# Graph attention on one core: edge weights of the third stage through PSUM, and a forward scan in place in PSUM

## The chip, the cores and the metric

The kernel runs on one core of a Trainium2 chip. The metric is the device time of one launch in microseconds (us), as a median of several runs; lower is better.

## The reference, cut to what matters

Two graph layers and two expert layers (each token goes to its two best experts), each added to a residual. The graph has N = 3125 nodes of width 256 and 53125 edges sorted by target node. Three times the kernel makes a softmax over the incoming edges of each node and adds up the weighted rows of the source nodes: twice in the first graph layer (4 heads, then 1), once in the second (8 heads, with dot products).

```python
def gat_layer(h, W, a_src, a_dst, src, dst, concat):          # edge stages 1 and 2
    hp = (h @ W.T).reshape(n, nh, nf)
    e = (hp[src] * a_src).sum(-1) + (hp[dst] * a_dst).sum(-1)
    e = jnp.where(e > 0, e, NEG_SLOPE * e)
    e_max = jax.ops.segment_max(e, dst, num_segments=n)
    ex = jnp.exp(e - e_max[dst])
    ...
def _L1_gnn_ref(h, src, dst, W_qkv, b_qkv, W_out, b_out):      # edge stage 3
    ...
    score = jnp.einsum('ehd,ehd->eh', q[dst], k[src]) * SCALE
    mx = jax.ops.segment_max(score, dst, num_segments=n)
    ex = jnp.exp(score - mx[dst])
    denom = jax.ops.segment_sum(ex, dst, num_segments=n)
    attn = ex / denom[dst]
    msg = attn[:, :, None] * v[src]
    h_new = jax.ops.segment_sum(msg, dst, num_segments=n)
```

## The kernel before

`edges` is called three times, one stage after the other, and works through 48 batches of 10 tiles with 125 edges each. Per batch GpSimd issues ten indirect gathers (one per tile) that bring the source rows into `rowbuf`, of which there are three. VectorE makes the scores, two scans along the edges give each edge a running maximum (one forward into `fw`, one backward into `mx`), ScalarE takes the exponentials, VectorE scales the gathered rows by them (L950), and TensorE adds the rows up per node with one-hot matrices into `p_z`. A gather into a row buffer waits until TensorE has read the batch that was there before; VectorE starts a batch when its ten gathers have landed. In the first two stages (`dots` false) the exponentials are written twice, into `rowbuf` beside the rows and into PSUM (`p_ex`), and L950 reads those in PSUM; in the third (`dots` true) they are written into `rowbuf` alone and L950 reads them there. VectorE executes in the order of its program, and so do the others.

Of the kernel before, what the change touches and what calls it, by code (L numbers as in the profile page):

```python
# [19 lines left out]
F32 = mybir.dt.float32  # L20
# [5 lines left out]
N, D, E = 3125, 256, 53125  # L26
W = 125
# [3 lines left out]
S = 2  # L31
TE = S * W
# [10 lines left out]
FAR = -3.0e38  # L43
# [18 lines left out]
def build(nc, t):  # L62
    with ExitStack() as top:
        def sb(name, shape, dt=F32, stack=top):
            return stack.enter_context(nc.sbuf_tensor(name, shape, dt))
# [3 lines left out]
        def sem(name):  # L69
            sems[-1].append(nc.alloc_semaphore(name=name))  # L70
            return sems[-1][-1]
# [24 lines left out]
        v, a, g = nc.vector, nc.scalar, nc.gpsimd  # L96
# [478 lines left out]
        def edges(l, acc, scale):  # L575

            H, RW, dots = ATT[l]["H"], D + 2 * ATT[l]["H"], l == 2
            V0 = D if dots else 0
            GW = V0 + RW
            GH = GG * H  # L580
# [11 lines left out]
            name = f"e{l}_"  # L592
            with phase() as ph:
                rowbuf = [sb(f"{name}rowbuf{k}", [128, G, GW], F32, ph) for k in range(K)]
                idx = [sb(f"{name}idx{k}", [128, G], I32, ph) for k in range(K)]
                codet = [sb(f"{name}codet{k}", [W, G * W], F32, ph) for k in range(K)]
                gates = [sb(f"{name}gates{k}", [GH, TE + 1], F32, ph) for k in range(K)]
# [2 lines left out]
                prod = sb(f"{name}prod", [W, GG, 2 * D], F32, ph) if dots else sb(f"{name}prod", [W, G * H], F32, ph)  # L600
                sc = sb(f"{name}sc", [W, S, GH], F32, ph)
                df = sb(f"{name}df", [W, S, GH], F32, ph)
                fw = sb(f"{name}fw", [GH, TE], F32, ph)
                mx = sb(f"{name}mx", [GH, TE], F32, ph)
                p_all = ph.enter_context(nc.psum_tensor(name + "p_q", [W, NG * 512], F32))
                p_q = [p_all[:, k * 512:(k + 1) * 512] for k in range(NG)]
                p_z = [ph.enter_context(nc.psum_tensor(f"{name}p_z{k}", [W + 1, 512], F32)) for k in range(NZ)]
                p_turn = ph.enter_context(nc.psum_tensor(f"{name}p_turn", [128, 512], F32))
                p_sc, p_m = p_turn[0:GH, 0:TE], p_turn[0:W, TE:TE + S * GH]
                p_ex = None if dots else p_turn[0:W, TE + S * GH:TE + 2 * S * GH].rearrange("p (q h) -> p q h", h=H)  # L610
                p_iota = None if dots else ph.enter_context(nc.psum_tensor(name + "p_iota", [128, 512], F32))
                s_iota = sem(name + "iota")
                s_ld = [sem(f"{name}ld{k}") for k in range(K)]
# [17 lines left out]
                s_w = sem(name + "w")  # L631
                s_wv = sem(name + "wv")
# [52 lines left out]
                def _(act):  # L685
# [23 lines left out]
                    def weigh(n, k):  # L709
                        act.wait_ge(s_df, n + 1)  # L710
                        power = df[:].rearrange("p s (g h) -> p g s h", h=H)
                        into = [rowbuf[k][0:W, :, V0 + D:V0 + D + H]]
                        if not dots:
                            act.wait_ge(s_wv, n * 2)
                            into.append(p_ex)
                        for ex in into:
                            a.activation(ex.rearrange("p (g s) h -> p g s h", s=S), power,  # L717
                                         ACT.Exp, scale=scale).then_inc(s_w, 1)
# [63 lines left out]
                def _(pe):  # L782
# [45 lines left out]
                    def batch(n, k, r, ahead=True):  # L828

                        if dots:  # L830
                            wins = windows_of(mybir.EngineType.PE, n + 1) if ahead else None
                            turn_scores(n)
                        if ahead and dots:
                            spread(n + 1, (k + 1) % K, turn=n, wins=wins)
                        elif ahead:
                            spread(n + 1, (k + 1) % K)
                        elif dots:
                            turn_maxima(n)
                        pe.wait_ge(s_hot, n * G + G)
                        for g in range(GG + 1):  # L840
                            if ahead and g == TURNS[0]:
                                turn_scores(n + 1)
                            if ahead and g == TURNS[1]:
                                turn_maxima(n + 1)
                            if g in (0, GG // 2):
                                pe.wait_ge(s_wv, n * 2 + (1 + (g > 0)))
                            if g < GG:
                                pe.wait_ge(s_zb, n * GG + (g + 1))
                                if not dots:
                                    pe.wait_ge(s_acc, n * GG + (g + 1 + KZ * GG - NZ))  # L850
                                for q in range(S * g, S * g + S):
                                    mm(p_z[g % NZ][:, 0:RW], hot[k][:, q, :], rowbuf[k][0:W, q, V0:V0 + RW],
                                       start=q == S * g, stop=q == S * g + S - 1).then_inc(s_z, 1)
# [9 lines left out]
                def _(dve):  # L863
                    dve.sem_inc(s_mul, NG)
                    dve.sem_inc(s_sc, 1)
                    dve.sem_inc(s_red, 1)
                    dve.sem_inc(s_mx, K)
                    v.memset(acc[:], 0.0).then_inc(s_acc, KZ * GG)

                    def one_hot(n, k, q):  # L870
# [32 lines left out]
                    def batch(n, k, r, wins=None, ahead=True, count=G):  # L903

                        def add_before(lo, hi):
                            if wins is not None:
                                for q in range(lo, hi):
                                    add_up(n - 1, (k - 1) % K, q, wins, ahead)

                        dve.wait_ge(s_rows[k], r * (16 * G) + 16 * count)  # L910
                        if dots:
                            multiply(n, k, 0)
                            multiply(n, k, 1)
                            score(n, 0, s_red)
                            score(n, 1, s_sc)
                        else:
                            dve.wait_ge(s_q, n + (1 + K))
                            v.tensor_tensor(prod[:].rearrange("p (s g h) -> p s g h", s=S, h=H),
                                            rowbuf[k][0:W, :, D:D + H].rearrange("p (g s) h -> p s g h", s=S),
                                            p_q[0][:, 0:G * H].rearrange("p (s g h) -> p s g h", s=S, h=H),  # L920
                                            ALU.add).then_inc(s_mul, 1)
                            dve.wait_ge(s_mul, n + 2)
                            v.scalar_tensor_tensor(out=sc[:].rearrange("p s c -> p (s c)"),  # L923
                                                   in0=prod[:], scalar=0.2, in1=prod[:],
                                                   op0=ALU.mult, op1=ALU.max).then_inc(s_sc, 1)
                        add_before(DONE[0], DONE[1])
                        dve.wait_ge(s_tsc, n + 1)
                        dve.wait_ge(s_ld[k], r * 32 + 32)

                        v.tensor_tensor_scan(out=fw[:], data0=gates[k][:, 0:TE], data1=p_sc, initial=FAR,  # L930
                                             op0=ALU.add, op1=ALU.max).then_inc(s_fw, 1)
                        add_before(DONE[1], DONE[2])
                        dve.wait_ge(s_fw, n + 1)
                        v.tensor_tensor_scan(out=mx[:, ::-1], data0=gates[k][:, 1:TE + 1][:, ::-1],
                                             data1=fw[:, ::-1], initial=FAR,
                                             op0=ALU.add, op1=ALU.max).then_inc(s_mx, 1)
                        add_before(DONE[2], DONE[3])
                        dve.wait_ge(s_tm, n + 1)
                        v.tensor_tensor(rowbuf[k][0:W, :, V0 + D + H:V0 + RW].rearrange("p (g s) h -> p s g h", s=S),
                                        p_m.rearrange("p (s g h) -> p s g h", s=S, h=H),  # L940
                                        first[:, :, bass.ds(n * GG, GG)].unsqueeze(3).to_broadcast([W, S, GG, H]),
                                        ALU.mult)
                        v.tensor_tensor(df[:].rearrange("p s c -> p (s c)"), sc[:].rearrange("p s c -> p (s c)"), p_m,
                                        ALU.subtract).then_inc(s_df, 1)
                        add_before(DONE[3], DONE[4])
                        dve.wait_ge(s_w, n + 1 if dots else n * 2 + 2)
                        for part in (slice(0, S * (GG // 2)), slice(S * (GG // 2), G)):
                            rows = rowbuf[k][0:W, part, V0:V0 + D].rearrange("p q (h d) -> p q h d", h=H)
                            weight = rowbuf[k][0:W, part, V0 + D:V0 + D + H] if dots else p_ex[:, part, :]
                            v.tensor_tensor(rows, rows, weight.unsqueeze(3).to_broadcast(  # L950
                                [W, part.stop - part.start, H, D // H]), ALU.mult).then_inc(s_wv, 1)
                        add_before(DONE[4], GG)
# [1265 lines left out]
```

## Time and profile before

| | |
|---|---|
| time, median of 3 runs | 3251.41 us (3245.01 to 3269.31) |
| profiled execution | 3246.53 us, span 3244.8 us |
| TensorE busy | 2587.5 us (80%) |
| VectorE busy | 2002.9 us (62%) |
| GpSimd busy | 1755.0 us (54%) |
| ScalarE busy | 1288.1 us (40%) |

The profile records one execution. Its span is the stretch from the first to the last instruction; the busy times are of one engine over the whole span and so mix stages of different kinds. The three edge stages run one after the other, so what a batch of one stage gains or loses counts 48 times in the span. A row of a group names line, engine and operation, output <- inputs, shapes and count, then busy time and mean duration, then the idle time of that engine ahead of these instructions and what ended it.

### The profile page before, as it was taken

Reading aid. Unit: us, or ns where it says so; the run is one execution under the profiler, and the core shown is the slowest. Engines: PE = TensorE matmul, PEld = TensorE weight load, DVE = VectorE, ACT = ScalarE, POOL = GpSimd, SP = SyncE. Lnnn points to the kernel's source line nnn. Section 1 sums busy time; section 2 is a strip of 40 time slices with the busy share of each in tenths; the row PEclk is TensorE's granted clock in tenths of the full one; section 3 lists DMA queues with packets and bytes.
Section 4 is the critical chain, followed back from the end, with each engine's and each line's share of the span. In section 5 each row is a group of like instructions: output and inputs, shape, how many; then the busy total and the mean of one; then the engine's idle time right before and its main releaser. Section 6 shows DMA issues by size and latency. Waiting matters only on the chain. (4 is left out here: it accounts for less than half of the span.)

```text
span 3244.8 us, 53877 instructions
## 1 busy us (share of the span) xinstructions
PE 2587.5 (80%) x12400; PEld 2104.3 (65%) x12401; DVE 2002.9 (62%) x4425; ACT 1288.1 (40%) x2956; POOL 1755.0 (54%) x1712
## 2 busy tenths in 40 slices
PE   4688888886887888866999367888888877699996
PEld 3466666665665666655999145666666656699996
DVE  4677777665776676775333748888888885422221
ACT  3333333323343333332223126656666644133332
POOL 0677777732777777700454017777777723133332
PEclk9667767777777777775999688888888886699998
DMA  5566666633666666505666447888888701756554
GB/s 99 161 155 161 153 160 156 156 77 108 157 154 158 149 156 154 146 10 180 204 212 196 116 126 234 234 233 232 230 236 233 233 16 44 247 180 185 185 182 126
DMA packets 216031, 529.98 MB, mean 163 GB/s; under 512 B 67602, under 2 KB 109075, under 8 KB 207693
## 3 DMA queue, kind: packets, MB, share of 16 engines
q0 software_dynamic: 100512, 281.90, 34.8%
q1 hardware_dynamic: 112765, 245.49, 23.8%
q10 hardware_dynamic: 2688, 1.82, 0.2%
q8 instruction: 27, 0.44, 0.1%
q14 instruction: 39, 0.32, 0.0%
HBM read 489.21 MB, written 43.06 MB: 164 GB/s over the span
## 5 line engine op out<-in xcount | busy, mean ns | idle before, releaser
L677 POOL DMA_INDIRECT e_rowbuf<-row_tab,e_idx x1422 | 1433.3, 1008 | 715.9 <-issue 329.8
L135 PE MATMUL e_p_z<-e_rowbuf,e_hot 125*126 125x264 f32 (+2 forms) x2880 | 922.3, 476 | 26.5 <-DVE e_rowbuf L950 20.1
L135 PEld LDWEIGHTS e_p_z<-e_rowbuf,e_hot 125*126 125x126 f32 x2880 | 643.4, 234 | 180.2 <-issue 44.5
L750 ACT ACTIVATE e_zb<-e_p_z 30x264 f32<-30x264 f32 (+1 forms) x480 | 174.7, 379 | 513.5 <-PE e_p_z L135 510.5
L1873 ACT ACTIVATE x_ht<-x_p_h,x_pack 128x128 f32<-128x128 f32 x704 | 201.2, 368 | 437.0 <-PE x_p_h L135 437.0
L135 PEld LDWEIGHTS x_p_h<-x_xt,x_pack 128*128 128x128 f32 x2816 | 338.1, 194 | 6.0
L135 PE MATMUL x_p_h<-x_xt,x_pack 128*128 128x128 f32 x2816 | 338.5, 277 | 0.0
L135 PE MATMUL x_p_y<-x_w,x_ht 128*128 x1408 | 323.4, 379 | 0.0
L135 PE MATMUL e_p_q<-z,e_codet 125*125 x960 | 304.7, 478 | 20.7 <-ACT e_codet L695 20.7
L135 PEld LDWEIGHTS e_p_q<-dwin,e_codet 125*125 125x125 f32 x1920 | 265.2, 222 | 77.7 <-issue 74.5
L135 PE MATMUL e_p_q<-dwin,e_codet 125*125 x1920 | 266.5, 271 | 49.4 <-issue 26.6
L879 DVE TENSOR_TENSOR acc<-acc,e_p_z 126x264 f32 (+1 forms) x480 | 199.4, 416 | 140.6 <-ACT e_zb L750 125.3
L871 DVE TENSOR_SCALAR e_hot<-e_p_iota,mcode 125x126 f32<-125x126 f32 x960 | 283.5, 339 | 0.0
L135 PEld LDWEIGHTS x_p_y<-x_w,x_ht 128*128 128x128 f32 x1408 | 258.3, 190 | 30.2
L950 DVE TENSOR_TENSOR e_rowbuf<-e_rowbuf,e_p_turn 125x1024 f32<-125x1024 f32 x192 | 276.2, 1481 | 0.8 <-ACT e_p_turn L717 0.8
L135 PEld LDWEIGHTS e_p_q<-z,e_codet 125*125 125x125 f32 x960 | 220.6, 239 | 72.1 <-issue 22.2
L817 PE MATMUL e_p_turn<-ident,e_sc 125*20 125x125 f32 (+2 forms) x288 | 71.7, 343 | 237.1 <-DVE e_sc L923 143.5
L693 ACT ACTIVATE e_codet<-e_codet,iota_neg 125x1250 f32<-125x1250 f32 x144 | 191.9, 1333 | 135.7 <-DMA e_codet<-code_tab 84.6
L1793 POOL DMA_INDIRECT sum_tab<-x_yb,x_home x56 | 89.4, 1596 | 256.8 <-DVE x_yb L1909 253.9
L817 PEld LDWEIGHTS e_p_turn<-ident,e_sc 125*20 125x20 f32 (+2 forms) x288 | 22.3, 101 | 304.8 <-issue 301.8
L695 ACT ACTIVATE e_codet<-e_codet,ones 125x1250 f32<-125x1250 f32 x144 | 192.7, 1338 | 4.7
L1907 DVE TENSOR_TENSOR x_yt<-x_p_y,x_b 128x256 f32<-128x256 f32 x120 | 51.0, 425 | 230.2 <-PE x_p_y L135 230.2
(350 smaller groups left out, 3094.2 us busy)
## 6 DMA issues: line engine op xcount, KB each, us to landing
e_codet<-code_tab SPq DMA_DIRECT2D x144, 610.4 KB
x_pack<-in_pack SPq DMA_DIRECT2D x56, 1030.0 KB, 5.1
x_pack<-in_pack SPq DMA_DIRECT2D x64, 516.0 KB, 3.5
e_rowbuf<-row_tab,e_idx POOLq DMA_INDIRECT x1422, 5.6
x_w<-in_w SPq DMA_DIRECT2D x16, 512.0 KB, 7.8
x_w<-in_w SPq DMA_DIRECT2D x8, 1024.0 KB, 11.9
x_got<-y_tab SPq DMA_DIRECT2D x10, 560.0 KB
row_tab<-kv SPq DMA_DIRECT2D x5, 1120.0 KB
```

Source lines behind the costliest of these rows:

```text
L135: return nc.tensor.matmul(*args, **kw)
L677: g.indirect_dma_start(out=rowbuf[k][:, q, 0:ATT[l]["ROW"]], out_offset=None, in_=row_tab[l], in_offset=bass.IndirectOffsetOnAxis(ap=idx[k ...
L693: a.activation(codet[k][:], codet[k][:], ACT.Abs, bias=iota_neg[0:W, :]).then_inc(s_far, 1)
L695: a.activation(codet[k][:], codet[k][:], ACT.Relu, scale=-1.0, bias=ones[0:W, 0:1]).then_inc(s_codet, 1)
L750: a.activation(zb[k][96:W + 1, g, :], p_z[g % NZ][96:W + 1, 0:RW], ACT.Copy).then_inc(s_zb, 1)
L817: last = nc.tensor.transpose(p_sc[:, k * W:(k + 1) * W], sc[:, k, :], ident[0:W, 0:W])
L871: v.tensor_scalar(hot[k][:, q, :], p_iota[0:W, 0:W + 1], mcode[:, q % S, bass.ds(n * GG + q // S, 1)], None, ALU.is_equal).then_inc(s_hot, 1)
L879: v.tensor_tensor(into, into, zb[k % KZ][:, g, :] if dots else p_z[g % NZ][:, 0:RW], ALU.add).then_inc(s_acc, 1)
L950: v.tensor_tensor(rows, rows, weight.unsqueeze(3).to_broadcast([W, part.stop - part.start, H, D // H]), ALU.mult).then_inc(s_wv, 1)
L1793: g.indirect_dma_start(out=sum_tab, in_=yb[k][:], in_offset=None, out_offset=bass.IndirectOffsetOnAxis(ap=home[:, b:b + 1], axis=0), compu ...
L1873: a.activation(ht[k % 2][:, j, :], p_h[k % 2][:, j, :], ACT.Relu if f == 0 else ACT.Gelu, bias=pack[k][:, cf["ob"] + j:cf["ob"] + j + 1]). ...
L1907: v.tensor_tensor(yt[k % 2][:], p_y[k % 2][:, 0:D], bias, ALU.add).then_inc(s_yt, 1)
```

## The change

In the third stage the exponentials are now written twice as well, first into `p_ex` in PSUM and then into `rowbuf`, and L950 reads its weights from `p_ex`. TensorE waits for the second write ahead of a batch's first `p_z` product. In all three stages the forward scan writes over the scores in PSUM (`p_sc`) instead of into `fw` in SBUF, and the backward scan reads them from there; `fw` is gone.

```diff
-                fw = sb(f"{name}fw", [GH, TE], F32, ph)
...
-                p_ex = None if dots else p_turn[0:W, TE + S * GH:TE + 2 * S * GH].rearrange("p (q h) -> p q h", h=H)
+                p_ex = p_turn[0:W, TE + S * GH:TE + 2 * S * GH].rearrange("p (q h) -> p q h", h=H)
...
                         into = [rowbuf[k][0:W, :, V0 + D:V0 + D + H]]
-                        if not dots:
+                        if dots:
+                            act.wait_ge(s_wv, n * 2 + 2)
+                            into.insert(0, p_ex)
+                        else:
                             act.wait_ge(s_wv, n * 2)
                             into.append(p_ex)
...
-                                pe.wait_ge(s_wv, n * 2 + (1 + (g > 0)))
+                                pe.wait_ge(s_wv, n * 2 + (1 + (g > 0) + (2 if dots else 0)))
+                            if dots and g == 0:
+                                pe.wait_ge(s_w, n * 2 + 2)
...
+                    if dots:
+                        dve.sem_inc(s_wv, 2)
...
-                        v.tensor_tensor_scan(out=fw[:], data0=gates[k][:, 0:TE], data1=p_sc, initial=FAR,
+                        v.tensor_tensor_scan(out=p_sc, data0=gates[k][:, 0:TE], data1=p_sc, initial=FAR,
                                              op0=ALU.add, op1=ALU.max).then_inc(s_fw, 1)
...
                         v.tensor_tensor_scan(out=mx[:, ::-1], data0=gates[k][:, 1:TE + 1][:, ::-1],
-                                             data1=fw[:, ::-1], initial=FAR,
+                                             data1=p_sc[:, ::-1], initial=FAR,
                                              op0=ALU.add, op1=ALU.max).then_inc(s_mx, 1)
...
-                        dve.wait_ge(s_w, n + 1 if dots else n * 2 + 2)
+                        dve.wait_ge(s_w, n * 2 + (1 if dots else 2))
                         for part in (slice(0, S * (GG // 2)), slice(S * (GG // 2), G)):
                             rows = rowbuf[k][0:W, part, V0:V0 + D].rearrange("p q (h d) -> p q h d", h=H)
-                            weight = rowbuf[k][0:W, part, V0 + D:V0 + D + H] if dots else p_ex[:, part, :]
+                            weight = p_ex[:, part, :]
                             v.tensor_tensor(rows, rows, weight.unsqueeze(3).to_broadcast(
                                 [W, part.stop - part.start, H, D // H]), ALU.mult).then_inc(s_wv, 1)
```

## Rows read from the trace of the kernel before

**Rows 1.** Groups of instructions by shape, third stage, from 2100 to 2500 us.
```profile
L677 POOL DMA_INDIRECT e_rowbuf<-row_tab,e_idx x283 | 315.5, 1115 | 86.3 <-issue 70.4 <-PE e_p_z L135 14.6 <-DMA e_gates<-gate_tab 1.2
...
L950 DVE TENSOR_TENSOR e_rowbuf<-e_rowbuf 125x1536 f32<-125x1536 f32 x29 | 50.9, 1756 | 0.0
...
L890 DVE TENSOR_TENSOR e_prod<-e_rowbuf,e_p_q 125x1024 f32<-125x1024 f32 x28 | 34.2, 1222 | 43.0 <-DMA e_rowbuf<-row_tab,e_idx 39.2 <-PE e_p_q L135 3.8
```

**Rows 2.** Timeline of one batch there: start, duration, engine, instruction, idle before.
```profile
2311.11 2.89 DVE L950 TENSOR_TENSOR e_rowbuf<-e_rowbuf 125x1024 f32<-125x1024 f32 x2
2311.19 1.97 POOL L677 DMA_INDIRECT e_rowbuf<-row_tab,e_idx  x1 [0.30 <-issue]
...
2313.46 1.36 POOL L677 DMA_INDIRECT e_rowbuf<-row_tab,e_idx  x1 [0.30 <-issue]
```

**Rows 3.** Groups of instructions by shape, an earlier edge stage, from 300 to 700 us.
```profile
L677 POOL DMA_INDIRECT e_rowbuf<-row_tab,e_idx x307 | 295.1, 961 | 93.6 <-issue 69.5 <-PE e_p_z L135 23.5 <-DMA e_gates<-gate_tab 0.6
...
L950 DVE TENSOR_TENSOR e_rowbuf<-e_rowbuf,e_p_turn 125x1536 f32<-125x1536 f32 x32 | 56.0, 1749 | 0.0
```

## The prediction

> In the third stage GpSimd sets the pace: in 400 us its 283 gathers take 315.5 us, and nearly all the rest is its own issue gap, so one gather costs 400/283 = 1.413 us and a batch 14.1 us. VectorE waits for landed rows, 39.2 us over 28 batches or 1.4 us per batch [rows 1]. The scaling itself gains nothing from PSUM: 1756 ns with its weights in SBUF against 1749 ns in PSUM [rows 1, 3].
>
> What the change removes is a collision. While the scaling runs with all its operands in SBUF, gathers stretch to 1.97 and 1.36 us [rows 2]. In the earlier stage, where the scaling reads its weights from PSUM, a gather's mean is 961 ns against 1115 [rows 1, 3]. There 307 gathers fit into 400 us, 1.303 us each [rows 3]. If the third stage reaches that pace, it saves 0.11 us on each of its 474 gathers, about 52 us. VectorE's slack of 1.4 us per batch covers the 1.1 us that this asks, but little more, so the next bound, the chain through VectorE and TensorE, lies close behind; I take off a few us for it. The second exponential goes to ScalarE behind the one that VectorE waits for, off the path. The scan in place moves some traffic off SBUF in all stages, but gathers in the earlier stage are at 961 ns already [rows 3], so I count nothing for it.
>
> The strongest way to the other side: the stretch comes from something else that stays, and the extra exponential and tighter waits add some 0.25 us to each of 48 batches, which gives 3264 us.
>
> I expect 3204 us, with a range from 3185 to 3238, and chances of 0.80 for faster by over 1%, 0.17 for within 1%, and 0.03 for slower by over 1%.

## The result and the profile after

The changed kernel takes 3223.91 us (median of 14 runs, 3211.0 to 3250.14) against 3247.83 us before (median of 14 runs): a ratio of 0.9925 with a 95% interval of 0.9907 to 0.9943, so about 24 us, or 0.75%, less.

| | before | after |
|---|---|---|
| time, median | 3247.83 us | 3223.91 us |
| profiled execution, span | 3246.53 us, 3244.8 us | 3213.89 us, 3212.1 us |
| GpSimd busy | 1755.0 us | 1693.3 us |
| VectorE busy | 2002.9 us | 2004.9 us |
| first to last gather, edge stage 1 | 598.5 us | 594.6 us |
| first to last gather, edge stage 2 | 599.2 us | 594.8 us |
| first to last gather, edge stage 3 | 669.1 us | 636.8 us |

The profiled execution of the changed kernel is one of its quicker ones. Its span is 32.7 us shorter than the one before. The third stage, from its first to its last gather, gave 32.3 us, the two earlier stages 3.9 and 4.4 us, and outside the three stages 7.9 us were lost; no run shows whether the change causes that loss.

The groups by shape of the changed kernel, third stage, from 2100 to 2500 us (L676 is the gather, L956 the scaling, L896 the multiply that opens a batch):

```profile
L676 POOL DMA_INDIRECT e_rowbuf<-row_tab,e_idx x299 | 295.8, 989 | 104.8 <-issue 77.0 <-PE e_p_z L135 16.6 <-DMA e_gates<-gate_tab 11.2
...
L956 DVE TENSOR_TENSOR e_rowbuf<-e_rowbuf,e_p_turn 125x1536 f32<-125x1536 f32 x30 | 52.4, 1746 | 0.0
...
L956 DVE TENSOR_TENSOR e_rowbuf<-e_rowbuf,e_p_turn 125x1024 f32<-125x1024 f32 x30 | 36.6, 1221 | 1.5
L896 DVE TENSOR_TENSOR e_prod<-e_rowbuf,e_p_q 125x1024 f32<-125x1024 f32 x30 | 36.6, 1219 | 20.0 <-DMA e_rowbuf<-row_tab,e_idx 12.1 <-PE e_p_q L135 6.1 <-issue 1.7
```

Against [rows 1], 299 gathers fit into the same 400 us instead of 283, and their mean fell from 1115 to 989 ns. The scaling's own time is as it was (1746 against 1756 ns). GpSimd's waits for tables (`e_gates`: the tables of a batch, its index list among them) rose from 1.2 to 11.2 us, and VectorE's wait for rows fell from 39.2 to 12.1 us.

The timeline of the changed kernel there, columns as in [rows 2]:

```profile
2303.28 2.88 DVE L956 TENSOR_TENSOR e_rowbuf<-e_rowbuf,e_p_turn 125x1024 f32<-125x1024 f32 x2
...
2303.64 0.95 POOL L676 DMA_INDIRECT e_rowbuf<-row_tab,e_idx  x1 [0.30 <-issue]
...
2304.90 0.95 POOL L676 DMA_INDIRECT e_rowbuf<-row_tab,e_idx  x1 [0.30 <-issue]
...
2313.74 0.41 DVE L885 TENSOR_TENSOR acc2x<-acc2x,e_zb 126x272 f32 x1
2313.79 1.20 POOL L676 DMA_INDIRECT e_rowbuf<-row_tab,e_idx  x1 [0.30 <-issue]
```

Under the scaling the gathers now take 0.95 us, where [rows 2] had 1.97 and 1.36. What is still stretched (1.20 us) stands beside the add-up L885, the instruction that adds a batch's sums per node to the running sums. In the third stage it reads two SBUF tiles; in the earlier stages one of its inputs lies in PSUM (`p_z`). The same add-up in the kernel before (L879), first in an earlier stage from 300 to 700 us, then in the third from 2100 to 2500 us:

```profile
L879 DVE TENSOR_TENSOR acc<-acc,e_p_z 126x264 f32 x161 | 67.4, 419 | 50.4 <-ACT e_zb L750 45.6 <-issue 2.2
...
L879 DVE TENSOR_TENSOR acc2x<-acc2x,e_zb 126x272 f32 x140 | 59.4, 425 | 4.0
```

What the third stage's gathers take above the undisturbed 0.953 us can be sorted by the VectorE instruction that ended 0.82 to 0.83 us ahead of the gather's end (worked out from the single gathers of the two traces). Before, 53.1 us in 84 gathers go with the scaling and 17.2 us in 66 with the add-up. After, none go with the scaling and 16.9 us in 62 with the add-up.

The gathers of the whole third stage, before, as one group (the first wait for tables is the one ahead of the stage, 139.4 us long):

```profile
L677 POOL DMA_INDIRECT e_rowbuf<-row_tab,e_idx x474 | 522.0, 1101 | 287.5 <-DMA e_gates<-gate_tab 144.8 <-issue 119.2 <-PE e_p_z L135 23.5
```

and after (the wait ahead of the stage is 139.9 us):

```profile
L676 POOL DMA_INDIRECT e_rowbuf<-row_tab,e_idx x474 | 468.6, 989 | 309.0 <-DMA e_gates<-gate_tab 157.4 <-issue 122.1 <-PE e_p_z L135 29.5
```

These two rows are a ledger of GpSimd's time in the stage. The gathers themselves became 522.0 − 468.6 = 53.4 us shorter. Inside the stage GpSimd waited 17.5 us for tables (157.4 − 139.9) instead of 5.4 (144.8 − 139.4), 6.0 us more for row buffers that TensorE had not read yet, and 2.9 us more in issue gaps. 53.4 − 12.1 − 6.0 − 2.9 = 32.4, the 32.3 us by which the stage is shorter.

### The profile page after: what moved, and what is told of

Its sections match the earlier page's. It is cut to its first block and busy times, and to the rows that moved or that the text cites. A ratio compares the mean times of both kernels' runs of the same rounds, so it can differ in the third digit from the quotient of the medians.

```text
span 3212.1 us, 54067 instructions
## 1 busy us (share of the span) xinstructions
PE 2585.6 (80%) x12400; PEld 2106.1 (66%) x12401; DVE 2004.9 (62%) x4425; ACT 1292.0 (40%) x3004; POOL 1693.3 (53%) x1712
## 5 line engine op out<-in xcount | busy, mean ns | idle before, releaser
L676 POOL DMA_INDIRECT e_rowbuf<-row_tab,e_idx x1422 | 1371.6, 965 | 738.2 <-issue 325.7
L135 PE MATMUL e_p_z<-e_rowbuf,e_hot 125*126 125x264 f32 (+2 forms) x2880 | 931.8, 480 | 28.3 <-DVE e_rowbuf L956 24.2
L956 DVE TENSOR_TENSOR e_rowbuf<-e_rowbuf,e_p_turn 125x1024 f32<-125x1024 f32 (+1 forms) x288 | 414.4, 1480 | 7.1 <-ACT e_p_turn L719 4.9
L135 PE MATMUL e_p_q<-z,e_codet 125*125 x960 | 290.8, 461 | 20.2 <-ACT e_codet L694 20.2
L885 DVE TENSOR_TENSOR acc<-acc,e_p_z 126x264 f32 (+1 forms) x480 | 200.1, 417 | 145.6 <-ACT e_zb L752 128.8
L135 PEld LDWEIGHTS e_p_q<-z,e_codet 125*125 125x125 f32 x960 | 212.1, 230 | 69.7 <-issue 25.8
```

The costliest lines, as they stand in the source:

```text
L135: return nc.tensor.matmul(*args, **kw)
L676: g.indirect_dma_start(out=rowbuf[k][:, q, 0:ATT[l]["ROW"]], out_offset=None, in_=row_tab[l], in_offset=bass.IndirectOffsetOnAxis(ap=idx[k ...
L885: v.tensor_tensor(into, into, zb[k % KZ][:, g, :] if dots else p_z[g % NZ][:, 0:RW], ALU.add).then_inc(s_acc, 1)
```

## Experiments

### The weights through PSUM alone

The change without the scan in place: `fw` in SBUF is put back.

```diff
-                        v.tensor_tensor_scan(out=p_sc, data0=gates[k][:, 0:TE], data1=p_sc, initial=FAR,
+                        v.tensor_tensor_scan(out=fw[:], data0=gates[k][:, 0:TE], data1=p_sc, initial=FAR,
...
-                                             data1=p_sc[:, ::-1], initial=FAR,
+                                             data1=fw[:, ::-1], initial=FAR,
```

> The third stage's weights go through PSUM as in the change, but the forward scan writes to SBUF as before. Theory 1 (the gain is the collision between gathers and the all-SBUF scaling of the third stage): the gathers' mean in the third stage falls from 1101 ns to about 1000 (989 with the whole change), the stretch from its first to its last gather from 669 to about 640 us, the two earlier stages stay at 961 ns and 599 us; the kernel is 16 to 28 us faster than before. Rival (the scan is what cleared the way for gathers): the third stage's gathers stay above 1070 ns and the kernel gains less than 8 us.

Measured: 3227.88 us against 3247.12, ratio 0.9934 (0.9918 to 0.9951). The third stage's gathers, as above (139.2 us of the wait for tables are ahead of the stage):

```profile
L677 POOL DMA_INDIRECT e_rowbuf<-row_tab,e_idx x474 | 471.3, 994 | 324.7 <-DMA e_gates<-gate_tab 173.9 <-issue 124.2 <-PE e_p_z L135 26.6
```

The gathers fell to 994 ns as theory 1 has it, 50.7 us less in sum. The first-to-last stretch in the profiled execution was 655.9 us, not 640: GpSimd waited 34.7 us for tables (173.9 − 139.2), 29.3 more than before, and so only 13.2 of the 50.7 us reached the stage. That execution took 3239.75 us, the other three 3222.73 to 3230.6. The kernel's gain of 19 us is inside the 16 to 28 expected; the rival is out.

### The scan in place alone

The kernel before with the change's two scans (`fw` is gone), and nothing else of the change.

> The forward scan writes over the scores in PSUM in all stages; the third stage's weights stay in SBUF and there is no second write of the exponentials. Theory 1: the backward scan no longer reads two SBUF tiles, so the two earlier stages gain about 4 us each (gathers from 961 to 952 ns, longest below 1000), and the third stage's gathers stay above 1070 ns; in all 5 to 14 us faster than before. Rival (the scan carries the gain): third-stage gathers near 1000 ns and over 20 us gained.

Measured: 3234.89 us against 3247.12, ratio 0.9965 (0.9954 to 0.9976), 12 us less. The gathers of the first stage (columns: shortest, median and longest in ns, start of first and last), before:

```profile
L677 POOL DMA_INDIRECT e_rowbuf<-row_tab,e_idx x474: 949/953/1384, 88.3 to 686.8; - x158
```

and with the scan alone:

```profile
L676 POOL DMA_INDIRECT e_rowbuf<-row_tab,e_idx x474: 949/953/973, 88.1 to 682.9; - x158
```

and those of the third stage with the scan alone:

```profile
L676 POOL DMA_INDIRECT e_rowbuf<-row_tab,e_idx x474 | 513.9, 1084 | 288.5 <-DMA e_gates<-gate_tab 147.1 <-issue 117.6 <-PE e_p_z L135 23.8
```

The longest gather of the first stage went from 1384 to 973 ns; the stage's stretch became 598.5 − 594.8 = 3.7 us shorter, the second's 4.5 us (599.2 to 594.7). As theory 1 has it, the scan is a smaller part of the same effect, in the two earlier stages. The third stage's gathers took 8.1 us less and its stretch is 662.1 us, 7.0 shorter, but that can't be put down to the scan: most of the 8.1 us (53.1 less 46.8) is time that goes with the scaling, which this run leaves as it was, and in the next run the third stage, with nothing changed in it, has gathers of 514.4 us as well.

### All stages with their weights in SBUF

The kernel before, with the change's main part turned round in the first two stages.

```diff
-                            weight = rowbuf[k][0:W, part, V0 + D:V0 + D + H] if dots else p_ex[:, part, :]
+                            weight = rowbuf[k][0:W, part, V0 + D:V0 + D + H]
```

> The kernel before, but the first two stages also read the scaling's weights from the row buffer in SBUF; both writes of the exponentials stay. Theory 1: their gathers rise from 961 ns towards the third stage's 1101 and are stretched where the scaling runs; GpSimd waits for TensorE 37 us in each of these stages, which swallows a part, so each gets 20 to 60 us longer and the kernel takes 3290 to 3360 us. Rival (where the weights lie does not matter to gathers, and the third stage's long gathers come from something else in it): no change within 0.3%, gathers stay at 961 ns, since the scaling itself takes the same time from either memory.

Measured: 3341.88 us in one run against 3247.12, 95 us more. Groups from 300 to 700 us, to be read beside [rows 3]:

```profile
L677 POOL DMA_INDIRECT e_rowbuf<-row_tab,e_idx x294 | 311.4, 1059 | 89.6 <-issue 68.9 <-PE e_p_z L135 20.1 <-DMA e_gates<-gate_tab 0.6
...
L950 DVE TENSOR_TENSOR e_rowbuf<-e_rowbuf 125x1536 f32<-125x1536 f32 x30 | 52.5, 1751 | 0.0
```

and its timeline there:

```profile
508.06 2.88 DVE L950 TENSOR_TENSOR e_rowbuf<-e_rowbuf 125x1024 f32<-125x1024 f32 x2
508.42 1.68 POOL L677 DMA_INDIRECT e_rowbuf<-row_tab,e_idx  x1 [0.30 <-issue]
...
510.41 1.36 POOL L677 DMA_INDIRECT e_rowbuf<-row_tab,e_idx  x1 [0.30 <-issue]
```

The scaling takes the same time (1751 against 1749 ns), the gathers beside it do not: 1059 ns on average instead of 961, the longest 2557 ns. The stages became 46.3 and 43.4 us longer (644.8 and 642.6 us), and their gathers 46.4 and 43.6 us (501.8 and 499.6 us against 455.4 and 456.0). These two stretches hold 89.7 of the 95 us. Where the weights lie decides how long the gathers take, and in these stages nearly all of it reaches the time.

The third stage of this run is that of the kernel before, and is an example of how a stage differs between executions (140.1 us of the wait for tables are ahead of it):

```profile
L677 POOL DMA_INDIRECT e_rowbuf<-row_tab,e_idx x474 | 514.4, 1085 | 300.1 <-DMA e_gates<-gate_tab 157.2 <-issue 118.2 <-PE e_p_z L135 24.6
```

Its gathers took 7.6 us less than in the profile before (522.0), GpSimd waited 17.1 us for tables instead of 5.4, and the stretch was 672.5 us instead of 669.1.

### The changed kernel with half the score reduction

```diff
-                        v.tensor_reduce(into, prod[:, lo:hi, :].rearrange("p g (s h d) -> p g s h d", s=S, d=D // H),
+                        v.tensor_reduce(into, prod[:, lo:hi, :].rearrange("p g (s h d) -> p g s h d", s=S, d=D // H)[:, :, :, :, 0:D // H // 2],
```

> The changed kernel with the third stage's score reduction cut to half of each head's elements: about 1.4 us less VectorE work per batch in the chain from multiply to scan; the scores are then half dot products. Theory 1a (with the collision gone, the third stage is held by the chain through VectorE and TensorE): its first-to-last gather stretch falls from 637 to 615 to 625 us, and the kernel is 12 to 22 us faster than the changed kernel (3202 to 3212 us). Rival 1b (GpSimd still sets the pace, its remaining stretched gathers and issue gaps are the loss): stretch within 5 us of 637, time within 6 us of the changed kernel.

Measured: 3214.05 us, ratio to the kernel before 0.9904 (0.9871 to 0.9937), an interval that overlaps the changed kernel's. The first-to-last stretch of the third stage is 636.9 us, against 636.8 in the changed kernel. The waits from 2100 to 2500 us (who waited for whom: us in total, times, longest):

```profile
DVE e_prod L896 <- DMA e_rowbuf<-row_tab,e_idx: 52.1, 23, 3.7
...
POOL e_rowbuf L676 <- DMA e_gates<-gate_tab: 17.8, 13, 3.8
...
POOL e_rowbuf L676 <- PE e_p_z L135: 7.0, 23, 0.3
```

VectorE, with less to do, only waits longer for rows (52.1 us against 12.1), so in the profiled executions theory 1a in its plain form falls: VectorE alone does not hold the stage. Rival 1b, which had both the stretch and the time unmoved, holds for the stretch. The medians differ by 9.9 us, more than rival 1b and less than theory 1a allowed; since the intervals overlap, a small gain is neither shown nor excluded.

### The changed kernel with index lists loaded three batches earlier

In the third stage a batch's index list has six buffers and a semaphore of its own. It is still issued behind a backward scan, but behind that of the sixth batch ahead of its own instead of the third.

```diff
-                        pool.wait_ge(s_ld[k], r * 32 + 32)
+                        if dots:
+                            pool.wait_ge(s_ix[k], r * 16 + 16)
+                        else:
+                            pool.wait_ge(s_ld[k], r * 32 + 32)
...
+                    def load_ahead(n, k, r, more=True):
+                        codes(n, k % K)
+                        tables(n, k % K)
+                        if more:
+                            indices(n + K, (k + K) % KI, s_ix[(k + K) % KI])
```

> The changed kernel, with the third stage's index lists in six buffers instead of three and loaded three batches earlier, so that a gather no longer waits for the tables that are loaded after a backward scan. Theory 2 (a new wait: GpSimd, now quicker, stands at tables that have not landed, 17.5 us in the changed kernel's third stage and 32 us in the run with the weights alone, and this takes back part of the gain): that wait is gone, the stage's first-to-last gather stretch falls from 637 to 620 to 628 us, and the kernel takes 3203 to 3216 us. Rival (the chain of VectorE and TensorE holds the stage, the wait is only where GpSimd shows it): the wait moves to row buffers that TensorE has not read yet, the stretch stays within 5 us of 637 and the time within 6 us of 3224.

Measured: 3211.54 us against 3250.59, ratio 0.9881 (0.9864 to 0.9897), below the changed kernel's interval. The profiled execution took 3222.74 us, the other three 3207.36 to 3212.74:

```profile
L698 POOL DMA_INDIRECT e_rowbuf<-row_tab,e_idx x474 | 467.4, 986 | 318.4 <-DMA e_idx<-srcs_tab 137.3 <-issue 104.1 <-PE e_p_z L135 77.0
```

All 137.3 us of the wait for tables are now ahead of the stage. But the wait for row buffers rose to 77.0 us and the stretch is 647.5 us. So by the times the table wait was worth some 12 us (3223.91 to 3211.54), and the trace, of an execution that gained little of that, shows the wait for tables gone and a longer one for TensorE in its place. How the other three executions spent this time no trace shows.

### The changed kernel with a lighter add-up

```diff
-                        v.tensor_tensor(into, into, zb[k % KZ][:, g, :] if dots else p_z[g % NZ][:, 0:RW], ALU.add
-                                        ).then_inc(s_acc, 1)
+                        if dots:
+                            v.tensor_reduce(into[:, 0:D], zb[k % KZ][:, g, 0:D].unsqueeze(2), AX, ALU.add)
+                            v.tensor_tensor(into[:, D:RW], into[:, D:RW], zb[k % KZ][:, g, D:RW], ALU.add
+                                            ).then_inc(s_acc, 1)
```

> The changed kernel, but the third stage's add-up of 256 columns reads the batch's sums alone (a reduction over one element) and leaves out what had been added before; only the 16 columns of weights are still added from two SBUF tiles. Theory 3 (the add-up is the collision that remains: gathers at 989 ns on average against 952 in the earlier stages): the third stage's gathers fall to 952 to 962 ns, longest below 1200, and the stretch from 637 to 620 to 632 us if GpSimd sets the pace. Rival (the remaining long gathers come from something else, or GpSimd no longer sets the pace): gathers stay at 980 or more, or they shorten and the waits for tables and row buffers take up what they give, stretch within 5 us of 637.

Measured: 3222.94 us, ratio 0.9929 (0.9909 to 0.9949), as the changed kernel. The third stage's gathers (139.9 us of the wait for tables ahead of the stage):

```profile
L676 POOL DMA_INDIRECT e_rowbuf<-row_tab,e_idx x474 | 451.6, 953 | 337.1 <-DMA e_gates<-gate_tab 166.1 <-issue 122.6 <-PE e_p_z L135 48.4
```

Theory 3 holds for the cause: the gathers fell from 989 to 953 ns, the longest from 1552 to 987, so the add-up was the collision that remained. It falls for the time: GpSimd then waited 48.4 us for row buffers and 26.2 (166.1 − 139.9) for tables, and the stretch was 647.8 us. Two instructions in place of one add VectorE time (404 + 163 ns against 426 ns, and VectorE was busy for 561 us of the stage instead of 547) where the gathers gave back 17.0 us, so the run does not show that a free removal would gain nothing.

The third stage of the profiled executions side by side, in us; the wait ahead of the stage is taken off the waits for tables:

| kernel | first to last gather | gathers | tables | row buffers | issue |
|---|---|---|---|---|---|
| before | 669.1 | 522.0 | 5.4 | 23.5 | 119.2 |
| changed | 636.8 | 468.6 | 17.5 | 29.5 | 122.1 |
| weights alone | 655.9 | 471.3 | 34.7 | 26.6 | 124.2 |
| scan alone | 662.1 | 513.9 | 7.7 | 23.8 | 117.6 |
| changed, half reduction | 636.9 | 470.2 | 28.7 | 11.0 | 128.0 |
| changed, early index lists | 647.5 | 467.4 | 0.0 | 77.0 | 104.1 |
| changed, lighter add-up | 647.8 | 451.6 | 26.2 | 48.4 | 122.6 |

## Why the prediction had the cause right and the gain too large

The main cause of the measured outcome, shown: indirect gathers that GpSimd issues are held up when they start while VectorE runs an instruction with two inputs in SBUF. The change moves one input of two such instructions into PSUM: of the scaling of the gathered rows in the third edge stage, and of the backward scan in all three. The 474 gathers of the third stage took 522.0 us before (1101 ns each) and 468.6 us after (989 ns each), and the time that they were held beside the scaling went from 53.1 us to nothing. Of the 53.4 us by which the gathers became shorter, 32.3 reached the stage in the profiled execution, and about 24 us is what the median shows (3247.83 to 3223.91 us). The proof by the opposite: when the two earlier stages of the kernel before also read the scaling's weights from SBUF, their gathers went from 961 to 1059 ns and the kernel from 3247.12 to 3341.88 us, though the scaling itself took 1751 ns instead of 1749.

The measured gain of 0.75% lies in the band within 1%, which the prediction gave a chance of 0.17; it gave 0.80 to a gain of over 1%.

The Trainium skill, page "SBUF — State Buffer", section "Who interferes with whom", says that a VectorE instruction with two SBUF inputs contends with a GpSimd instruction that reads SBUF, because its second input comes through an interface that both share. The traces agree for an indirect gather, whose index list lies in SBUF: 1.97 us beside the scaling with both inputs in SBUF, 0.95 us beside the same scaling with one input in PSUM.

Point by point:

- That GpSimd set the third stage's pace held for the kernel before: in 669.1 us it waited only 28.9 us for tables and row buffers. That the scaling would not get faster itself held too: its larger half took 1756 ns before and 1746 after.
- That gathers are held beside the scaling, and no longer once its weights lie in PSUM, held. The size of the gain was taken from the pace of an earlier stage: one gather in 1.303 us there against 1.413, so 0.11 us on each of 474 gathers, about 52 us, waits included. The gathers by themselves became 53.4 us shorter, but that agreement is luck, since the pace fell only to 636.8/474 = 1.34 us and gave 32.3 us. The earlier stage was not like the third in one thing that bears on it: its add-up reads one input in PSUM, while the third stage's reads both in SBUF and still holds gathers, at 989 ns on average instead of the earlier stage's 961. With an add-up that reads one SBUF tile the third stage's gathers took 953 ns, 17.0 us less in sum.
- That the second write of the exponentials would be off the path held: VectorE stood 1.5 us in 30 batches ahead of the scaling.
- The step that failed is the term for the next bound. The prediction had the chain through VectorE and TensorE close behind and took "a few us" off for it, about 5 of 52 by its sum (3251.4 − 52 + 5 = 3204). In the profiled execution 21 of the 53 us were taken back: 12.1 us more of GpSimd waiting for a batch's tables, whose loading is issued after an earlier batch's backward scan, 6.0 us more for row buffers that TensorE had not read, and 2.9 us in issue gaps. With the weights moved alone the gathers gave 50.7 us and the median only 19 us. So a gain of 47 us was forecast and 24 measured. A wait for tables that stood at 5.4 us in the stage before was not looked at as a bound that a faster GpSimd runs into.
- A term set to nothing was not nothing. The prediction counted nothing for the forward scan in place, by which the backward scan reads one input in PSUM. This scan in place, alone, made the kernel 12 us faster (3247.12 to 3234.89 us, ratio 0.9965, interval 0.9954 to 0.9976). The prediction read the mean of the earlier stages' gathers, 961 ns, as undisturbed; the longest was 1384 ns, and with the backward scan reading one PSUM tile it was 973 ns and the mean 953. In the profiled executions that is some 4 us in each earlier stage; where the other 4 of the 12 us come from is not shown: the third stage's gathers took 8.1 us less in that run, but they took 7.6 us less also in a run that changed nothing in that stage. Without this part the forecast of 3204 us would have missed by more.
- The two parts, the weights in PSUM and the scan in place, gained 19 and 12 us alone, and 24 together. The intervals are too wide (16 to 27, 8 to 15, 18 to 30 us) to say that they share a part.

What holds the third stage now is, as far as these runs show, not one engine. With VectorE's score reduction halved, the stage's stretch from first to last gather stayed at 636.9 us (636.8 in the changed kernel), and VectorE waited 52.1 us for rows in 400 us instead of 12.1. With the remaining stretched gathers gone instead (953 ns each, by a lighter add-up that costs VectorE an instruction more), the stretch was 647.8 us and GpSimd waited 48.4 us for row buffers and 26.2 for tables. With index lists loaded three batches earlier the time fell to 3211.54 us (ratio to the kernel before 0.9881, interval 0.9864 to 0.9897), so the wait for tables was a true part of what was taken back; in that run's profiled execution, of 3222.74 us, it had turned into a wait for TensorE. That the loops through GpSimd and through VectorE and TensorE are about equally long would fit these runs; it is argued and not shown. What makes the stage's stretch differ between executions (636.8 to 655.9 us over the profiles with the weights in PSUM) stays open. The mean granted clock of TensorE, as a share of full speed, does not sort them: 0.88 at 636.8 us, and 0.87 at 636.9, 647.5, 647.8 and 655.9.

## What to carry to other kernels

Where GpSimd issues gathers all the time, look at which VectorE instructions overlap the long ones, and move one of their two SBUF inputs into PSUM if it is small: here the instruction cost the same (1756 and 1746 ns), the gathers did not (1.97 and 0.95 us). Look at the longest of a group and not only at its mean: a mean of 961 ns hid gathers of 1384. Before the pace of another stage is taken as the goal, look for the instructions that differ between the two: the earlier stages' add-up read PSUM, the third stage's did not. And when the engine that sets the pace gets faster, size the next waits from its own list of releasers, small ones too: the wait for tables grew from 5.4 to 17.5 us here, and to 34.7 with the weights moved alone.

## What the runs showed of the hardware

A held gather ends a fixed time after the VectorE instruction that held it. Before, the pair of scalings ended at 2311.11 + 2.89 = 2314.00 us and the gather that started under it at 2313.46 + 1.36 = 2314.82, 0.82 us later; with the weights read from SBUF in all stages 508.06 + 2.88 = 510.94 and 510.41 + 1.36 = 511.77, 0.83 later. Over the third stage before, it was 0.82 to 0.83 us for 150 of the 151 gathers that took over 0.98 us, held by scalings and add-ups, and in the two earlier stages 0.76 to 0.77 us for the 32 held by the backward scan. An undisturbed gather takes 0.95 us, so what collides would lie near its start (an estimate: 0.95 − 0.82 = 0.13 us into it); with the weights read from SBUF in all stages a gather that started at 507.17 us, ahead of the scaling at 508.06, kept its 0.95 us.

That the cost depends so sharply on when the gather starts was not expected. In the third stage before, 12 gathers started 0.07 to 0.09 us after the first of the scaling's two instructions and took 1.97 us. Seven others started within 0.01 us of the recorded start of the second and kept their 0.95 us, though it ran on beyond their end:

```profile
2299.13 1.80 DVE L950 TENSOR_TENSOR e_rowbuf<-e_rowbuf 125x1536 f32<-125x1536 f32 x1
2299.14 0.95 POOL L677 DMA_INDIRECT e_rowbuf<-row_tab,e_idx  x1 [0.30 <-issue]
```

VectorE paid little on its side. Those seven instructions took 1.79 to 1.80 us, the other 39 of that size 1.75; in the earlier stages the scaling took 1751 ns on average with the collision and 1749 without.
